# Products of ones regrouped, the norm's power ahead of the angle steps, and the last residual first, in a two-layer transformer on eight cores

### Which function is being tuned?

```python
x = x + xattn0(layernorm(x), ctx, pos, pos)   # 32 heads of 8, axial RoPE on q and k, softmax, Wout + bias
x = x + ffn0(layernorm(x))                    # 8 experts, top 2, shared expert, core path
x = x + xattn1(layernorm(x), ctx, mask)       # 16 heads of 128 on 8 kv heads, softmax, Wo
x = x + ffn1(layernorm(x))                    # fp8 gated: (gelu(x@Wg) * (x@Wu)) @ Wl, all operands rounded to e4m3

def layernorm(x, eps=1e-05):
    return (x - x.mean(-1)) / sqrt(x.var(-1) + eps)

def xattn0(x, ctx, pos_map, ctx_pos_map):
    q = (x @ Wq).reshape(b, n, 32, 8)
    k, v = split(ctx @ Wkv, 2)
    q, k = apply_axial_rope(q, pos_map), apply_axial_rope(k, ctx_pos_map)   # cos and sin of pos * freqs
    w = softmax(einsum('bqhd,bkhd->bhqk', q, k) / sqrt(8))
    return einsum('bhqk,bkhd->bqhd', w, v) @ Wout + bout
```

### What was edited?

In TensorE's stream the 8 products of ones at the start and the 4, 4 and 3 around the turns are gone, and behind the context's turn there are 5 in place of 2. In GpSimd's stream the power of the first norm comes ahead of four more angle steps. The turned queries of the third group take bank 0 in place of bank 5, and ScalarE copies the fourth group's keys out one unit later. GpSimd waits for x's second turned copy in the experts before it scales the first chunk of weights. At the end the second residual and its variance come ahead of the first gated product on VectorE, and the last norm ahead of that product's bounding and rounding.

```diff
--- before.py
+++ after.py
@@ -39,7 +39,6 @@
 GUNITS = N_UNITS // GROUPS
 GHEADS = GUNITS * PER
 NE = 5
-WARM = 8
 VW = HD0 + 1
 VPARTS = 3
 TWO_PI = 2 * np.pi
@@ -185,7 +184,7 @@
     t.sem = sem
     t.ps = Banks(nc, es, ring=range(6), own={
 
-        ("warm", 0): [0], ("warm", 7): [7], "ct": [7], "kk": [2], "qq": [3], "v": [6], "xt": [4, 5], ("kt", 1): [4], ("qt", 1): [5], ("qt", 2): [5], ("qt", 3): [7], "kt": [0], "qt": [1],
+        ("warm", 0): [0],  "ct": [7], "kk": [2], "qq": [3], "v": [6], "xt": [4, 5], ("kt", 1): [4], ("qt", 1): [5], ("qt", 2): [0], ("qt", 3): [7], "kt": [0], "qt": [1],
         "top": [2, 3], "score": [4, 5, 0], "mix": [6], "neg": [7], "at": [7], "proj": [7], "idle": [1], "k1": [2, 3], "v1": [1, 3],
 
         ("v1", 0): [2], ("v1", 1): [3], "xt1": [5], "h": [0], "router": [5], ("hid", 0): [4, 2, 3, 1], ("hid", 1): [4, 2, 0, 1], ("k1", 2): [1], ("k1", 3): [1],
@@ -321,7 +320,7 @@
     rope.angles(pool)
     pool.wait_ge(t.sem("ln_var_ready"), 1)
     pool.tensor_tensor(t.rstd[:], t.var[:], t.half[:], ALU.pow).then_inc(t.sem("ln_rstd_ready"), 1)
-    rope.bounded_angles(pool)
+    rope.reduced_angles(pool)
     for b in range(NB):
         pool.memset(rope.stack[b][:, 0:H0, 3 * HD0:SLOT].bitcast(F32), 0.0).then_inc(t.sem("stacks_cleared"), 1)
         pool.memset(rope.stack[b][:, H0:2 * H0, 3 * HD0:3 * HD0 + 2].bitcast(F32), 1.0).then_inc(t.sem("stacks_cleared"), 1)
@@ -461,14 +460,13 @@
     def multiply(self, pe, moe, vis):
         t, ps, sem = self.t, self.t.ps, self.t.sem
         pe.wait_ge(sem("ones_ready"), 1)
-        warm(pe, self.t, WARM)
         pe.wait_ge(sem("identity_ready"), 1)
         pe.wait_ge(sem("ctx_loaded"), 16)
         o = ps.claim(pe, ("ct",))
         for b in range(NB):
             last = pe.transpose(o[:, b * P:(b + 1) * P], t.ctx[:, b, :], t.ident[:])
         ps.fill(last, ("ct",))
-        warm(pe, self.t, 2)
+        warm(pe, self.t, 5)
         for b in range(NB):
             o = ps.claim(pe, ("xt", b))
             pe.wait_ge(sem("ln0_ready"), b + 1)
@@ -490,17 +488,14 @@
                 last = pe.matmul(o[:, b * D:(b + 1) * D], self.xt[:, b, k * P:(k + 1) * P], self.weight("wq", k, D),
                                  start=k == 0, stop=k == DK - 1, skip_group_check=True)
         ps.fill(last, ("qq",))
-        warm(pe, t, 4)
         for g in range(2):
             self.turn(pe, "kt", g)
         o = ps.claim(pe, ("v",))
         for b in range(NB):
             last = pe.matmul(o[:, b * D:(b + 1) * D], t.ctx_t[:, b * P:(b + 1) * P], wkv[:, D:2 * D], start=True, stop=True)
         ps.fill(last, ("v",))
-        warm(pe, t, 4, 7)
         for g in range(2):
             self.turn(pe, "qt", g)
-        warm(pe, t, 3, 7)
         for n in range(GUNITS):
             self.tops(pe, n)
             moe.idle(pe, 1)
@@ -695,7 +690,7 @@
                 ps.empty(act.activation(self.probs[n % NE][:], score[:], ACT.Exp, scale=HD0 ** -0.5), ("score", n))
             else:
                 act.activation(score[:], score[:], ACT.Exp, scale=HD0 ** -0.5).then_inc(sem("probs_ready"), 1)
-            if n == 0:
+            if n == 1:
                 self.keep(act, "k", 3)
             if n in self.TURNED_AT:
                 self.att_out(act, self.TURNED_AT.index(n))
@@ -812,8 +807,7 @@
 
     def angles(self, pool):
 
-        t, sem, c = self.t, self.t.sem, self.t.pool
-        angle, both, tmp, high = self.angle, self.both, self.tmp, self.high
+        t, sem, c, angle, tmp = self.t, self.t.sem, self.t.pool, self.angle, self.tmp
         pool.wait_ge(sem("pos_loaded"), 16)
         ang = angle[:].rearrange("p b (c f) -> p b c f", f=2)
         c.do(pool.tensor_copy(ang[:, :, :, 0], t.pos[:]))
@@ -822,14 +816,14 @@
             c.do(pool.tensor_scalar(tmp[:, n], angle[:], shift, 1 / TWO_PI, ALU.add, ALU.mult))
         c.join(pool)
         c.step(pool, pool.tensor_scalar(tmp[:], tmp[:], ROUND, ROUND, ALU.add, ALU.subtract))
+
+    def reduced_angles(self, pool):
+
+        sem, c, angle, both, tmp, high = self.t.sem, self.t.pool, self.angle, self.both, self.tmp, self.high
         c.do(pool.tensor_scalar(high[:], tmp[:], -TWO_PI_HI, 0.0, ALU.mult, ALU.add))
         c.step(pool, pool.tensor_scalar(tmp[:], tmp[:], -TWO_PI_LO, 0.0, ALU.mult, ALU.add))
         c.step(pool, pool.tensor_tensor(both[:], high[:], angle[:].unsqueeze(1).to_broadcast([P, 2, NB, NFREQ]), ALU.add))
         c.step(pool, pool.tensor_tensor(both[:], both[:], tmp[:], ALU.add))
-
-    def bounded_angles(self, pool):
-
-        sem, c, both = self.t.sem, self.t.pool, self.both
         c.do(pool.tensor_scalar(both[:, 0], both[:, 0], float(np.pi / 2), PI_IN, ALU.add, ALU.min))
         c.step(pool, pool.tensor_scalar(both[:, 1], both[:, 1], 0.0, PI_IN, ALU.add, ALU.min))
         pool.tensor_scalar(both[:], both[:], -PI_IN, None, ALU.max).then_inc(sem("angles_ready"), 1)
@@ -1207,6 +1201,7 @@
                 .then_inc(sem("router_bias_ready"), 1)
         self.exponentials(pool, 0)
         inverse_root(pool, t, 1, 1)
+        self.t.ps.wait_emptied(pool, ("xt1", 1))
         chunks.scale(pool, 0)
         self.exponentials(pool, 1)
         chunks.scale(pool, 1)
@@ -1600,9 +1595,9 @@
             if s == self.THIRD_RESIDUAL:
                 self.residual(dve, 0)
                 norm_variance(dve, t, t.x[3], 0)
-        gated.multiplied(dve, 0, 0)
         self.residual(dve, 1)
         norm_variance(dve, t, t.x[3], 1)
+        gated.multiplied(dve, 0, 0)
 
     def residual(self, dve, b):
         t, ps = self.t, self.t.ps
@@ -1834,9 +1829,9 @@
 
     def vector(self, dve):
         t = self.t
+        norm_apply(dve, t, t.x[3], t.xn[3], 1, t.sem("ln3_ready"))
         self.bounded(dve, 0, 0)
         self.rounded(dve, 0, 0)
-        norm_apply(dve, t, t.x[3], t.xn[3], 1, t.sem("ln3_ready"))
         self.multiplied(dve, 0, 1)
         self.bounded(dve, 0, 1)
         self.rounded(dve, 0, 1)
```

### Where does the old version spend its time?

The page is one execution under the profiler, slowest core; times in us unless marked ns, Lnnn a source line. Parts: engine busy times, 40 slices in busy tenths (PEclk is TensorE's granted clock), DMA queues, the critical chain, the costliest instruction groups (busy, mean ns, idle before and its releaser), DMA issues.

```text
span 147.6 us, 3097 instructions; the slowest of 8 cores (145.8 to 147.6 us)
## 1 busy us (share of the span) xinstructions
PE 137.7 (93%) x1068; PEld 120.3 (82%) x1068; DVE 104.4 (71%) x274; ACT 92.9 (63%) x258; POOL 50.8 (34%) x106
## 2 busy tenths in 40 slices
PE   7679999999998989899998999999999998999991
PEld 7568956677897669889997798999999997989870
DVE  6427886686963986848877268998798797825781
ACT  4652693397986998598430367876657565766361
POOL 5680166789655626091001022221311313200100
PEclk9999999999999999999999999999999999999999
DMA  4579999999789300000000000000000000000002
GB/s 100 153 236 290 257 314 242 286 355 333 260 313 333 151 0 0 4 0 0 0 4 2 0 0 0 2 4 0 0 0 4 0 0 0 7 0 2 0 4 71
DMA packets 2848, 13.77 MB, mean 93 GB/s; under 512 B 784, under 2 KB 1552, under 8 KB 2192
## 3 DMA queue, kind: packets, MB, share of 16 engines
q1 hardware_dynamic: 2416, 13.55, 29.4%
q10 hardware_dynamic: 416, 0.02, 0.2%
HBM read 13.30 MB, written 0.26 MB: 92 GB/s over the span
## 4 chain that ended last, share of the span: by engine, by line
PE 70%; DVE 12%; ACT 8%; issue 3%; DMA 2%; POOL 2%; DVEq 0%; POOLq 0%
PE bank L1439 9%; PE bank L1477 7%; PE bank L1109 5%; PE bank L1450 5%; PE bank L601 4%; PE bank L1468 4%; PE bank L579 3%; PE bank L1026 3%; ACT hidden L1184 3%; PE bank L1092 3%; PE bank L1368 2%; PE bank L568 2%; DMA pos<-in_pos 2%; PE bank L386 2%; PE bank L490 2%
## 5 line engine op out<-in xcount | busy, mean ns | idle before, releaser
L1552 POOL TENSOR_TENSOR vision_probs<-vision_probs,vision_den 128x256 f32<-128x256 f32 x16 | 9.8, 612 | 29.9 <-DVE vision_den L1579 29.9
L1439 PEld LDWEIGHTS bank<-xt,vis 128*128 128x128 f32 x128 | 16.5, 191 | 1.7 <-ACT queries L1500 0.8
L1439 PE MATMUL bank<-xt,vis 128*128 128x128 f32 x128 | 17.0, 276 | 0.0
L1477 PE MATMUL bank<-vis,vision_mixed_t 128*128 128x256 f32 x64 | 16.3, 379 | 0.0
L1513 ACT ACTIVATE vision_probs<-vision_scores,vision_top 128x129 f32<-128x129 f32 x32 | 12.5, 394 | 2.4 <-DVE vision_top L1574 2.4
L379 POOL TENSOR_TENSOR ln_rstd<-ln_var,minus_half 128x1 f32<-128x1 f32 x6 | 3.3, 554 | 30.1 <-DVE ln_var L365 30.1
L1477 PEld LDWEIGHTS bank<-vis,vision_mixed_t 128*128 128x128 f32 x64 | 12.2, 190 | 1.6
L941 DVE TENSOR_REDUCE top<-bank 128x4 f32<-128x512 f32 x16 | 10.9, 687 | 2.8 <-PE bank L579 2.7
L1506 ACT ACTIVATE vision_mixed_t<-bank 128x256 f32<-128x256 f32 x16 | 6.1, 382 | 10.2 <-PE bank L1468 10.2
L1184 ACT ACTIVATE hidden<-bank,bias 128x128 f32<-128x128 f32 x42 | 11.5, 392 | 1.6 <-PE bank L1092 1.5
L386 PE MATMUL bank<-ones 128*128 128x128 f32 x70 | 11.2, 319 | 1.1 <-DVE ones L851 1.1
(11 more groups left out here) (206 smaller groups left out, 342.1 us busy)
## 6 DMA issues: line engine op xcount, KB each, us to landing
vis<-in_vis SPq DMA_DIRECT2D x1, 4096.0 KB, 30.2
gated_raw<-in_gated SPq DMA_DIRECT2D x1, 3072.0 KB, 13.3
moe<-in_moe SPq DMA_DIRECT2D x2, 1344.0 KB, 12.0
vis<-in_vis SPq DMA_DIRECT2D x1, 1024.0 KB, 11.0
front<-in_front SPq DMA_DIRECT2D x3, 256.0 KB, 4.9
moe<-in_moe SPq DMA_DIRECT2D x1, 520.0 KB, 12.5
rows<-in_rows SPq DMA_DIRECT2D x1, 388.0 KB, 19.2
x<-in_x SPq DMA_DIRECT2D x1, 256.0 KB, 3.5
```

The lines of the kernel that those rows point to most:

```text
L1439: last = pe.matmul(o[:, r * P:(r + 1) * P], self.weight("wq", k * H1 + g * REP + r, P), self.xt[b][:, k * P:(k + 1) * P], start=k == 0, st ...
L1477: last = pe.matmul(o[:, 0:D], self.zt[s % self.NT][:, r * P:(r + 1) * P], self.weight("wo", g * REP + r, D), start=g == 0 and r == 0, stop ...
L1552: pool.tensor_tensor(p, p, self.den[:, s, :].unsqueeze(2).to_broadcast([P, REP, P]), ALU.mult).then_inc(sem("attention_ready"), 1)
```

### How long did it take before?

| | before |
|---|---|
| median of 3 runs | 149.24 us (149.22 to 149.44) |
| the profiled execution | 149.43 us, its span 147.6 us |
| span of the cores | 145.8 to 147.6 us |
| TensorE busy (PE) | 137.7 us, 93% |
| VectorE busy (DVE) | 104.4 us, 71% |
| ScalarE busy (ACT) | 92.9 us, 63% |
| GpSimd busy (POOL) | 50.8 us, 34% |
| products of ones, all | 70 records, 11.2 us |
| chain that ended last, by engine | PE 70%, DVE 12%, ACT 8%, issue 3%, DMA 2%, POOL 2% |

### What happened to the run time?

The edit saved 1.5% of the run time.

| | before | after |
|---|---|---|
| median | 149.23 us (4 runs, 148.38 to 149.44) | 146.75 us (4 runs, three of them 146.70 to 146.77) |
| ratio, with its 95% interval | | 0.985 (0.981 to 0.989) |
| the profiled execution | 149.43 us, span 147.6 | 146.70 us, span 144.9 |
| spans of the cores | 145.8 to 147.6 | 143.6 to 144.9 |
| TensorE busy | 137.7 us, 93% | 132.0 us, 91% |

The forecast was 147.2 us, between 146.4 and 148.6.

A forecast was written before the change was run, and what follows sets the result against it. TensorE bounds the chain past the prologue; GpSimd, VectorE and TensorE in turn within it. Key product 0.6 us earlier, query product 1.9, first tops product 2.0, banks perhaps 0.2 more: 147.2 us, between 146.4 and 148.6.

The forecast's parts named there:

- The norm's power earlier: Prologue, GpSimd: the power, at 7.01 behind steps beginning at 5.84, can start about 1.17 us earlier; key product ends 0.6 earlier.
- The products of ones around the turns: Prologue, TensorE: three later groups take 0.89, 0.89 and 0.67 us, 2.45 together; only part gained, as turns wait for VectorE.
- TensorE's speed: Prologue query product: five products behind the context's turn bring full speed near its start, 1.72 us in place of 3.23.
- The forecast's other case: TensorE in the prologue: full speed comes no earlier than before; gain about 0.9 us, 148.3 us.
- The step that failed: Start of TensorE's stream: the eight products there did not lift its speed, half until about 14.3; no gain priced.
- The swapped banks: The two banks that swap: perhaps 0.2 us more, beyond the prologue's 2.0.
- The last residual first: End of the kernel, VectorE: gives nothing, since its last product ends at 135.04, when the residual started anyway.
- The strongest way to the other side: Gaps of almost 1 us ahead of the turns, or a rise only after 18 us, leave TensorE at half speed: 150.3 us.

### Why was the prediction right, and where its steps missed?

The forecast was 147.2 us against 149.24; measured were 146.75, so 2.5 us gained where 2.0 were expected. The main cause is the prologue of the slowest core: the first product of the attention units (below, the first tops product) starts at 16.93 in place of 19.12, 2.19 us earlier. Of this 0.84 us is there at the turn of x, because the first norm is ready earlier. The other 1.35 lies between the turn of x and the first tops product, 9.52 us in place of 10.87: TensorE, kept busy up to the norm, runs the query product in 2.23 us in place of 3.43, and the products of ones behind it are gone. The rest of the gain is one GpSimd wait in the experts, 0.6 us, that the forecast did not price. Undone one at a time from the changed kernel (146.75 us): the norm's power behind the angle steps again, 148.1 us; two products of ones in place of five behind the context's turn, 147.4; the GpSimd wait out, 147.4; the later products of ones back, 147.2 (one run); VectorE's order at the end back, 146.8; the eight products at the start back, 145.6. These steps don't add up to the gain: the power and the five products both work through the same query product, and leaving out the eight cost 1.1 us.

The slow query product and the ones behind it also overlap. From the turn of x to the first tops product it is 10.15 us with the query product at 3.44 us and the ones gone, 9.75 with it at 2.07 us and the ones put back, and 9.52 in the changed kernel, which has neither delay. One alone costs 0.63 or 0.23 us, both together cost 1.35 in the kernel before. In the changed kernel TensorE waits 0.81 us for VectorE's rotated keys behind the query product, and a delay of TensorE alone hides in part in such a wait.

- **The norm's power earlier.** The forecast gave it 1.17 us at the power and about 0.6 at the key product, the ones holding the turn of x back a little. Measured: the norm starts at 6.74 in place of 7.78, the turn of x at 7.41 in place of 8.25, with 0.2 us of waiting behind the ones. Right as a step, but its worth was mis-sized: putting the power back costs 1.4 us, in the trace 0.73 up to the turn of x and 0.76 behind it, where with 0.67 us of idle time behind the five products the query product ran at half speed on the slowest core (3.56 us).
- **The products of ones around the turns.** The forecast said that of their 2.45 us only part is gained, as the turns wait for VectorE. Right: with them put back it is 4.15 us from the turned keys to the first tops product in place of 3.92, 0.23 us, and 0.5 us in the time, which is a single run.
- **TensorE's speed.** The forecast had the five products keep the engine busy, full speed near the start of the query product, and 1.5 us less for it. Full speed came within the query product on the slowest core and ahead of it on six, so the product's time fell by 1.20 us there (3.43 to 2.23). The direction and cause held: with two products in place of five it was 3.44 us again on one core. The size did not: the forecast counted the whole of it, and with the ones gone a query product at half speed costs the chain 0.63 to 0.76 us, since the turned keys wait for VectorE, which follows the key product. The forecast's other case, full speed no earlier than before for a gain of 0.9 us, was priced too low as well: with two products in place of five, where the query product took up to 3.44 us, the kernel took 147.4 us, 1.8 us less than before, 0.6 of it from GpSimd's wait.
- **The step that failed: the eight products at the start did not lift the speed.** The forecast said this and left them without a price. It was read from one core, the slowest, and is true there and on one more. On the other six of the eight cores of the same execution the ones behind the context's turn took 0.61 to 0.97 us in place of 1.06: full speed had come, and was lost again behind a stretch with little work (on core 1 0.42 us of work between 6 and 8 us, then a granted clock of 0.50 from 9 to 11 us). The eight were useful and only lacked a continuation. With eight and five together every core runs the query product in 1.89 us and the kernel takes 145.6 us. The change put the five in and took the eight out, and either without the other leaves cores at half speed up to and into the query product.
- **The swapped banks.** The forecast gave them 0.2 us. Neither they nor ScalarE's later copy of the keys has a run of its own, but the trace shows no gain. The ninth tops product leads by 2.17 us, the first by 2.19. The score product ahead of it leads by 2.49 us (27.61 against 25.12), but the tops product behind that then waits 0.34 us for VectorE's maxima.
- **GpSimd's wait in the experts, left out of the sum.** Before, VectorE's norm took 1.03 us beside GpSimd's scaling of 0.83 us; with the scaling held back it takes 0.42, and the whole kernel moves up by 0.6 us. Without this wait the kernel takes 147.4 us, so it is what carried the gain past the forecast, and the rows for it stood in the trace of the kernel before. The Trainium skill, "SBUF — State Buffer", section "Who interferes with whom", says that VectorE and GpSimd share a pair of ports, and that a tensor_scalar of VectorE in a 2-port mode is blocked whole while GpSimd holds it. The trace agrees that the two hold each other up: the norm ended at 59.44, 0.15 us after the scaling, and with the wait out again it took 1.02 us. It does not show a norm blocked whole: only 0.20 us of it lie outside the scaling, 0.05 ahead and 0.15 behind, where it takes 0.42 alone. The collision itself was moved and not removed: the scaling now stretches a router operation of VectorE from 0.22 to 0.87 us, off the chain.
- **The last residual first.** The forecast said nothing is gained, as its last product ended at 135.04. Right, to 0.13 us that the trace shows lost at GpSimd's power (0.68 us in place of 0.55).
- **The strongest way to the other side.** Idle gaps ahead of the turns were to let TensorE fall back. They came, 0.81 and 0.61 us on the slowest core, and the value product between them took 1.03 us, as at full speed. These gaps did not take the speed away, nor did gaps of up to 1.22 us with the eight products back.

The forecast's 2.0 us was in substance the prologue alone, and that it came so near to the 2.19 us there is in part luck. Its gain at the query product was written as 1.9 us where its terms, 0.6 and 1.5, make 2.1; 2.0 for the prologue and 0.2 for the banks would have made 147.0 and not 147.2; the norm gave 0.84 instead of 0.6, the banks nothing, and the speed less than 1.5. Between the slowest cores of the two profiled executions the trace has 2.19 there, 0.62 at the GpSimd wait with 0.02 lost on the way, and 0.13 given back at the end: 2.19 - 0.02 + 0.62 - 0.13 = 2.66, beside 149.43 - 146.70 = 2.73 in their times.

### What carries over to other kernels?

Products that only keep TensorE busy are worth what they keep going up to the real work: here eight with two behind them lost the speed again on six cores, and eight with five kept it on all. Look at every core, by the duration of the same product, before calling a group useless, since the slowest core of one execution is a sample. Removing an operation from a chain gains only down to the next engine's wait, here 0.23 us of 2.45 in the trace. And when two engines' operations overlap in time, compare the duration of the same operation elsewhere: a norm of 1.03 us on the chain, beside its twin of 0.42, was worth 0.6 us, and one wait on a semaphore moved the collision to an operation off the chain.

### What did the runs show of the hardware?

- The same program reaches full speed at different times on the eight cores: in the kernel before by 6 us on six and near 14 on two, and the spans are 145.8 to 146.6 us on the six and 147.5 and 147.6 on the two. The Trainium skill, "TensorE: Matmul & The Clock Gate", section "What's actually happening", says that the measure behind the clock is not started by the kernel, so that the point of the rise varies, and gives 500 ns either way for it. The traces agree that it varies, and by more than that: in one execution of the changed kernel the key product, begun between 7.8 and 8.4 us on every core, ran at full speed on four cores (1.03 us) and at half speed on two (1.91 us), the slowest of them with the first part of the query product at half speed too (2.23 us in place of 1.89).
- Ahead of the first rise the granted clock of a stretch is no guide. Core 0 of the kernel before shows 1.00 in this stretch, in which its records ran at half speed, 0.43 us each where 0.215 is full; later falls are shown (0.50 on core 1):

```profile
12.00:14.30 2.30, 2.30 (x8) 1.80 (x8) 1.65 (x5) 0.63 (x1) 0.00 (x0) 1.00 0.99 306
```

- GpSimd's power on one column took 0.68 us in the changed kernel, where a VectorE operation with two inputs in memory had begun 0.15 us ahead of it, and 0.55 with the old order, where a like one began 0.15 us behind it. No run shows whether it is the order that counts.
